# Expert layers on 512 tokens at a time: transposed float32r products, sums on GpSimd

## The chip, the cores and the metric

The kernel runs on the 8 cores of one Trainium2 chip, one row of the batch on each; the cores don't exchange anything. The metric is the device time in microseconds of the slowest core, the median of the runs.

## The reference

`x` is 8 x 1024 x 128. It is layer-normalized, and the output is `x` plus two branches of the normalized `xn`:

```python
# branch 1: attention with fast weights, 16 heads of 64, in 16 chunks of 64 tokens
q, k, v = silu(xn @ Wq.T), silu(xn @ Wk.T), xn @ Wv.T
# for each chunk, from the states W_in, W_out of each head:
p_q = softmax(q @ W_in.T);  o = p_q @ W_out          # over the 64 inner units
p = softmax(k @ W_in.T);  a = v @ W_out.T;  s = sum(p * a)
W_in  = w_in_rate  * W_in  + lr_in  * k.T @ (p * a - p * s)
W_out = w_out_rate * W_out + lr_out * p.T @ v
# rates are chunk means of sigmoids of xn;  branch 1 is o @ Wo.T
# branch 2: 8 experts, each token keeps the experts of top probability 0.8
prob = softmax(xn @ Wr + br);  gate = prob * keep
h = relu(xn @ W1[e] + b1[e])                          # 128 -> 512
y = h @ W2[e] + b2[e]                                 # 512 -> 128
branch2 = sum over e of gate[:, e] * y
```

## The kernel before

All engines follow one schedule, written out by hand. A **unit** is one chunk of 64 tokens and one quad of 4 heads: 16 chunks x 4 quads = 64 units, in **slots** 0 to 65. In slot r PE makes, for unit r, the product of the states with the output weights and with q and k (`b_zm`, map and z); VectorE takes the maxima (`nmax`), ScalarE the exponentials (`ez`) and copies the map (`out_map`), VectorE the reciprocals (`erec`), GpSimd the probabilities (`pz`). In slot r + 1 PE makes `a`, transposes k, v and the probabilities into `b_ag`, ScalarE copies `p_tok`, GpSimd decays the states. In slot r + 2 PE makes the gradients and VectorE adds them to the states. The state product of slot r + 1 waits for the exponentials and the map of slot r, and for the states of four units before. Every eight units a tile of 128 tokens of attention is complete: two slots of the eight (odd chunk, odd quads) hold `attend`, half a tile each, into `b_y`, and VectorE adds it to `res`.

Other work is put behind these steps in each slot's queue. From slot 3 to slot 50, q/k (odd slots) or v (even slots) of the next step of 256 tokens are projected. For these and for the experts' first layer, operands are split in a high and a low float32r part, and `mm3` adds three products (high x high, high x low, low x high). Weights arrive in a ring of two buffers; ScalarE makes the high part (`split_hi`), GpSimd the low one (`split_lo`), one weight block of 512 columns in each of slots 1 to 8.

The experts run from slot 3. `up(i)`, i = 0 to 63, is half a first layer of one expert on a step of 256 tokens: two `mm3` of 256 columns into `b_up`, and two relus with bias by ScalarE into `hbuf`. `down(i)` is the second layer of one expert on a tile of 128 tokens, four float32 products of 128 columns (each runs as two half-passes in the trace) with hbuf as the stationary operand, so the result has the tokens on the partitions, and the gate is a scalar of each partition: VectorE multiplies and adds into `res` (`add_expert`, L1004). down(i - 2) stands behind up(i) in the same slot. The second bias goes through attention's group: `attend` ends with products of the transposed gates `gateT` with `b2_s`, both padded to 128 rows with zeros. Slots 61, 62 and 63 take two ups.

In PE's queue a slot is: state products, a, gradients, attend, transposes, projection, one-off work (second half's transposes and router), up, down. In ScalarE's: two exponentials, p_tok, two exponentials, map copy, one-off work, tanh or v copy, relu, split. In GpSimd's: decay, pz, one-off gate steps, split. The second half of the tokens (group 1) gets its layernorm in slots 10 to 16, its transposes in 17, its router and rates from 19 to 34.

Line 608 is the helper `mm` that issues every ordinary matmul, so rows are told apart by their tiles. Lines 524 (relu), 530 (exponential), 569 (map), 503 (tanh), 438 (pz), 429 (decay), 401 (split_lo), 1037 (nmax), 1004 (add_expert) and 382 (stores) are the ones used below.

Of the kernel before, what the change touches and what calls it, by code (L numbers as in the profile page):

```python
# [19 lines left out]
def build(nc, x, wqT, wkT, wvT, w1, w2, b2, front_pack, row_pack, state_pack, woT, out):  # L20
# [17 lines left out]
    GC = GTOK // CHUNK  # L38
    PARTS = ((0, 2), (2, GT), (GT, TILES))
# [5 lines left out]
    with ctx:  # L45
# [61 lines left out]
        gate = sb("gate", [P, TILES, E])  # L107
        gateT = sb("gateT", [P, L])
# [22 lines left out]
        hbuf = sb("hbuf", [P, 2, FT, TOK])  # L131
# [19 lines left out]
        split_load = [sem(f"split_load{n}") for n in range(6 + E)]  # L151
# [3 lines left out]
        out_load = sem("out_load")  # L155
        consts_set = sem("consts_set")
        zeros_set = sem("zeros_set")
# [60 lines left out]
        ZEROS = 2  # L218
# [11 lines left out]
        SPLIT += [(w1[e], [t[:, e] for t in w1_s]) for e in range(E)]  # L230
        QKV_SPLITS = 6
        VECTOR_SPLITS = 1
# [7 lines left out]
        FFN_SLOT = 3  # L240
        PROJ_SLOT = 3
        UPS = STEPS * E * 2
        FULL = (STEPS - 1) * STEP_UNITS + PROJ_SLOT
        EXTRA = 1
        SLOTS = UNITS + 2

        def ups_by(slot):

            left = UPS - (UNITS - FFN_SLOT)
            return min(max(slot - FFN_SLOT, 0) + max(left - EXTRA * max(UNITS - slot, 0), 0), UPS)  # L250

# [3 lines left out]
        def ys_at(slot):  # L255

            return [i - 2 for i in ups_at(slot) if i >= 2] + ([UPS - 2, UPS - 1] if slot == UNITS else [])

# [18 lines left out]
        LN_AT = {(10, 3): 0, (11, 1): 1, (11, 2): 2, (12, 1): 3, (14, 1): 4, (14, 2): 5, (15, 1): 6, (15, 2): 7, (16, 1): 8}  # L277
        RATE_AT = {(20, 3): 0, (21, 1): 1, (21, 2): 2}
        GATES_AT = ({(1, 1): 0, (1, 2): 1, (2, 1): 2, (2, 2): 3, (2, 3): 4, (3, 1): 5, (5, 1): 9, (5, 2): 10, (5, 3): 11,
                     (6, 0): 12},  # L280
                    {(26, 1): 0, (26, 2): 1, (27, 1): 2, (27, 2): 3, (28, 1): 4, (28, 3): 5, (30, 3): 9, (31, 1): 10,
                     (31, 2): 11, (31, 3): 12})

        GUESS_SLOT = 12
        POOL_GATES_SLOT, POOL_GATE_LINKS = (4, 29), (6, 7, 8)

        SIDE_READ_BY = [(rates_ready, 1), (rates_ready, 1), (tanh_lr_ready, 2), (rates_ready, 2)]
# [10 lines left out]
        def y_bank(i):  # L298

            return b_up if i == UPS - 1 else b_exp  # L300

# [22 lines left out]

        def ffn_of(i):

            return i // (2 * E), i // 2 % E, i % 2
# [13 lines left out]
        def _(eng):  # L341
# [28 lines left out]
            eng.wait_ge(zeros_set, 1)  # L370
            for dst, src in ((w2_s[:], w2.rearrange("e (t f) d -> f e t d", f=P)), (b2_s[0:E], b2)):
                eng.dma_start(dst, src).then_inc(out_load, 16)
            load_x(1)
            for n in range(LANDED + RING, len(SPLIT)):
                load_weights(n)


            for tile in range(TILES):
                step, t = divmod(tile, 2)
                eng.wait_ge(y_used, (step + 1) * 2 * E - 1 + t)  # L380
                eng.wait_ge(attn_added, tile + 1)
                eng.dma_start(out[tile * P:(tile + 1) * P], res[:, tile]).then_inc(out_stored, 16)
# [223 lines left out]
        def _(eng):  # L606
# [546 lines left out]
```

## Time and profile before

| | |
|---|---|
| median of 3 runs | 280.21 us (280.07 to 281.07) |
| the profiled execution | 279.6 us, span of its slowest core 277.7 us |
| spans of the eight cores | 274.6 to 277.7 us |
| PE busy | 261.0 us, 94% |
| ScalarE, VectorE, GpSimd busy | 198.8, 181.3, 100.6 us |

The span reaches from the first to the last instruction of the slowest core; the device time holds some 2 us around it. PE is TensorE's matmuls, whose ends are modelled; DVE is VectorE, ACT ScalarE, POOL GpSimd, SPq the queue of SyncE, which issues the transfers. A row with xN merges N instructions. An instruction may begin before the one ahead of it on its engine has ended, so the distance of two starts, not the duration, tells what one costs its engine.

### The profile page before, as it was taken

The numbers are of one execution on the slowest core, as the hardware profiler recorded it, in microseconds if no ns is written. First come the engines' busy times: TensorE is split into PE (matmuls) and PEld (weight loads), VectorE is DVE, ScalarE is ACT, GpSimd is POOL, SyncE is SP. The second block draws the span as 40 slices with busy tenths as digits, with TensorE's granted clock in tenths as the row PEclk, the third lists the DMA queues.
The fourth block names the chain that finished last, engine by engine and source line by source line (L and its number), as shares of the span: only waits on it lengthen the run. The fifth ranks groups of instructions, "written<-read, shape, count | busy, mean of one in ns | idle before, by whom it ended". The sixth has DMA issues, their size and how long they took to land.

```text
span 277.7 us, 11108 instructions; the slowest of 8 cores (274.6 to 277.7 us)
## 1 busy us (share of the span) xinstructions
PE 261.0 (94%) x4168; PEld 237.6 (86%) x4168; DVE 181.3 (65%) x786; ACT 198.8 (72%) x862; POOL 100.6 (36%) x152
## 2 busy tenths in 40 slices
PE   4759688999999999999999999999999999999996
PEld 3438587899999989999989989999999999999995
DVE  3714778758867868666678657677767677667422
ACT  2745888878877788667877767677767777777761
POOL 3432559554422323232254223223333234224210
PEclk9968999999999999999999999999999999999999
DMA  6998002200000000000000000000000000000000
GB/s 179 230 283 251 3 2 78 78 2 5 4 2 2 4 4 19 2 6 4 0 5 1 2 4 13 10 4 2 4 2 4 2 2 22 5 2 2 4 2 19
DMA packets 7876, 8.82 MB, mean 32 GB/s; under 512 B 2632, under 2 KB 4880, under 8 KB 7824
## 3 DMA queue, kind: packets, MB, share of 16 engines
q1 hardware_dynamic: 7600, 7.87, 10.5%
q8 instruction: 34, 0.56, 0.8%
q10 hardware_dynamic: 224, 0.24, 0.3%
q14 instruction: 18, 0.15, 0.2%
HBM read 7.59 MB, written 0.52 MB: 29 GB/s over the span
## 4 chain that ended last, share of the span: by engine, by line
PE 87%; ACT 3%; SPq 3%; DMA 3%; DVE 2%; issue 1%; DVEq 0%
PE b_exp L608 21%; PE b_up L608 15%; PE b_zm L608 14%; PE b_proj L608 11%; PE b_y L608 8%; PE b_ag L608 7%; PE b_ag L824 5%; DMA wo_s<-in_woT 3%; PE b_ag L828 2%; PE b_ag L825 2%; SPq L360 2%; ACT ez L530 2%; SPq L350 1%; DVE nmax L1037 0%; DVE qkT L989 0%
## 5 line engine op out<-in xcount | busy, mean ns | idle before, releaser
L530 ACT ACTIVATE ez<-b_zm,nmax 128x64 f32<-128x64 f32 x256 | 78.7, 319 | 50.6 <-DVE nmax L1037 50.5
L438 POOL TENSOR_TENSOR pz<-ez,erec 128x256 f32<-128x256 f32 x64 | 39.6, 618 | 125.7 <-DVE erec L1082 125.6
L608 PE MATMUL b_exp<-w_s,hbuf 128*128 128x128 f32 x504 | 66.9, 275 | 0.2 <-issue 0.2
L608 PEld LDWEIGHTS b_exp<-w_s,hbuf 128*128 128x128 f32 x504 | 61.6, 191 | 0.8 <-issue 0.6
L1037 DVE TENSOR_REDUCE nmax<-b_zm 128x4 f32<-128x256 f32 x64 | 27.1, 424 | 43.7 <-PE b_zm L608 43.5
L530 ACT ACTIVATION_READ_ACCUMULATOR ez<-b_zm,nmax 128x1 f32 x256 | 53.6, 209 | 0.0
L524 ACT ACTIVATE hbuf<-b_up,front_s 128x256 f32<-128x256 f32 x112 | 48.9, 513 | 0.7 <-PE b_up L608 0.7
L429 POOL TENSOR_TENSOR states<-states,rates 128x256 f32<-128x256 f32 x60 | 37.5, 625 | 27.2 <-PE b_ag L608 25.2
L1052 DVE TENSOR_TENSOR kv<-b_ag,rates 128x256 f32<-128x256 f32 x60 | 25.4, 424 | 17.9 <-PE b_ag L825 15.6
L608 PE MATMUL b_zm<-wo_s,states 64*64 64x128 f32 x512 | 29.0, 296 | 7.4 <-DMA wo_s<-in_woT 3.6
L608 PE MATMUL b_up<-xnT_hi,w_hi 128*128 128x256 f32 x112 | 32.5, 290 | 0.0
L608 PE MATMUL b_up<-xnT_hi,w_lo 128*128 128x256 f32 x112 | 31.5, 281 | 0.0
L608 PE MATMUL b_up<-xnT_lo,w_hi 128*128 128x256 f32 x112 | 31.3, 280 | 0.0
L1059 DVE CUSTOM_DVE_ANT_0 pa_tok<-b_ag,p_tok 128x64 f32<-128x64 f32 x120 | 22.1, 222 | 11.6 <-ACT p_tok L561 11.5
L1076 DVE SCALAR_TENSOR_TENSOR g_tok<-b_ag,s_tok,p_tok 128x64 f32<-128x64 f32 x120 | 28.2, 276 | 0.0
L608 PEld LDWEIGHTS b_zm<-wo_s,states 64*64 64x64 f32 x512 | 13.7, 132 | 15.4 <-issue 4.7
L608 PE MATMUL b_zm<-qkT,states 64*64 64x128 f32 x512 | 26.1, 271 | 0.0
L569 ACT ACTIVATE out_map<-b_zm 128x256 f32<-128x256 f32 x64 | 25.9, 405 | 0.0
L1071 DVE TENSOR_TENSOR states<-states,b_ag 128x256 f32<-128x256 f32 x60 | 25.0, 416 | 0.0
L561 ACT ACTIVATE p_tok<-b_ag 128x128 f32<-128x128 f32 x60 | 16.7, 278 | 10.9 <-PE b_ag L828 10.9
L1004 DVE SCALAR_TENSOR_TENSOR res<-b_exp,gate,res 128x128 f32<-128x128 f32 x63 | 21.6, 342 | 3.0 <-PE b_exp L608 2.9
L989 DVE SCALAR_TENSOR_TENSOR qkT<-tanh_s,b_proj 128x512 f32<-128x512 f32 x28 | 19.2, 685 | 4.7 <-ACT tanh_s L503 4.7
(152 smaller groups left out, 611.6 us busy)
## 6 DMA issues: line engine op xcount, KB each, us to landing
raw_ring<-in_w SPq DMA_DIRECT2D x6, 256.0 KB, 2.7
res<-in_x SPq DMA_DIRECT2D x2, 256.0 KB, 4.3
qkT<-in_wqT SPq DMA_DIRECT2D x2, 256.0 KB, 5.1
qkT<-in_wkT SPq DMA_DIRECT2D x2, 256.0 KB, 5.4
qkT<-in_wvT SPq DMA_DIRECT2D x2, 256.0 KB, 6.2
states<-in_state_pack SPq DMA_DIRECT2D x8, 64.0 KB, 5.0
wo_s<-in_woT SPq DMA_DIRECT2D x1, 512.0 KB, 7.2
qkT<-in_w SPq DMA_DIRECT2D x2, 256.0 KB, 8.3
```

What stands on the lines that cost most here:

```text
L429: eng.tensor_tensor(states[:, 0:2, bs], states[:, 0:2, bs], wd_s[:, :, bs, step * SC + c].unsqueeze(3).broadcast_to([P, 2, 2, CHUNK]), ALU ...
L438: eng.tensor_tensor(pz[:, r // QUADS % 2, r % QUADS], ez[:, r % 2], erec[:, r % 2].unsqueeze(2).broadcast_to([P, 4, CHUNK]), ALU.mult).the ...
L524: op = eng.activation(hbuf[:, e % 2, ft], up_bank(i)[:, n * TOK:(n + 1) * TOK], ACT.Relu, bias=b1_s[:, e * FT + ft:e * FT + ft + 1])
L530: return eng.activation(ez[:, r % 2, n], z_ps[:, n % 2, n // 2], ACT.Exp, bias=nmax[:, r % 2, n:n + 1], accum_out=esum[:, r % 2, n:n + 1])
L569: eng.activation(out_map[:, odd, 2 * k:2 * k + 2], map_ps, ACT.Copy).then_inc(map_ready, 1)
L608: return eng.matmul(o, a, b, start=start, stop=stop, **kw)
L1004: eng.scalar_tensor_tensor(res[:, tile], y_bank(i)[:, 0:D], gate[:, tile, e:e + 1], res[:, tile], ALU.mult, ALU.add).then_inc(y_used, 1)
L1037: eng.tensor_reduce(nmax[:, r % 2].rearrange("p (a b) -> p b a", b=2), z_ps, AX.X, ALU.max, negate=True)\
L1052: eng.tensor_tensor(kv[:, r % 2].rearrange("p a s d -> p (a s) d"), kv_ps.rearrange("p (a d) -> p a d", d=CHUNK), lr_s[:, k, :, step * SC ...
L1059: op = eng.tensor_tensor_reduce(out=pa_tok[:, h], in0=a_ps[:, h], in1=p_tok[:, r % 2, h], scale=1.0, scalar=0.0, op0=ALU.mult, op1=ALU.add ...
L1071: eng.tensor_tensor(blocks, blocks, grad_ps.rearrange("p h i d -> p i h d"), ALU.add).then_inc(state_ready, 1)
L1076: op = eng.scalar_tensor_tensor(g_tok[:, r % 2, h], a_ps[:, h], s_tok[:, r % 2, h:h + 1], p_tok[:, r % 2, h], ALU.subtract, ALU.mult)
```

## The change

- The second layer is split in float32r parts like the first and made transposed. An up is now one block of 128 hidden units of one expert on a group of 512 tokens: three products of 512 columns. `down(i)` takes block i of one expert: the weights are stationary, the hidden block moves, three products of 512 columns accumulate in `b_exp` over four downs. There are again 64 of each.
- ScalarE does both relus of an up from the same bank over all 512 tokens, one in full float32 (`h_full`), one as the rounded high part; GpSimd subtracts them for the low part (`lo_h`). down(i - 3) stands behind up(i): the layers are three units apart, in a ring of three.
- With tokens on the columns, the gate needs its row on all partitions. The transposed gates are stored to memory and each expert's row is loaded broadcast over 128 partitions (`gate_cols`, a ring of three). After an expert's four downs VectorE does (result + second bias) x gate over 512 tokens, GpSimd sums the experts in `ffnT`, PE transposes the sum of each group at its end (slots 58 and 64), VectorE adds it to `res`.
- Only half of the experts' weights are held at a time; the order is experts 0-3 for group 0, then group 1, then 4-7 for both. The second half is loaded and split in slots 27, 28, 31, 32, 35, 36, 39 and 40; slots 1 to 8 split four first and four second layers.
- The bias products and zero fills are gone. One up per slot runs from slot 4, two in slots 51 to 56. Group 1's layernorm, router and gates move to slots 2 to 20, and GpSimd's three gate steps stand in three slots. Stores of tiles 0 to 3 and 4 to 7 wait for their group's add.

```diff
-            return min(max(slot - FFN_SLOT, 0) + max(left - EXTRA * max(UNITS - slot, 0), 0), UPS)
+            return min(max(slot - FFN_SLOT, 0) + min(max(slot - EXTRA_SLOT, 0), EXTRAS), UPS)
...
+            return [i - LAG for i in ups_at(slot) if i >= LAG] + (list(range(UPS - LAG, UPS)) if slot == first_done else [])
...
-        T_SLOT, LOGITS_SLOT, ROUTE_SLOT = 17, 19, 25
-        SPREAD_SLOT = (1, 26)
-        EXP_SLOT = (1, 26)
-        GATE_T_SLOT = (7, 34)
+        T_SLOT, LOGITS_SLOT, ROUTE_SLOT = 9, 11, 12
+        SPREAD_SLOT = (1, 18)
+        EXP_SLOT = (1, 13)
+        GATE_T_SLOT = (7, 20)
...
+            def sum_expert(q):
+                g, e = expert_of(q)
+                if e == 0:
+                    return
+                eng.wait_ge(y_used, q + 1)
+                eng.tensor_tensor(ffnT[:, g], ffnT[:, g], gated[:], ALU.add).then_inc(ffnT_ready, 1)
+
+            def lo_h(i):
+
+                eng.wait_ge(h_ready, i + 1)
+                if i >= LAG:
+                    eng.wait_ge(down_mm, i - LAG + 1)
+                eng.tensor_tensor(h_s[1][:, i % LAG], h_full[:, i % LAG], h_s[0][:, i % LAG].bitcast(F32), ALU.subtract)\
+                    .then_inc(h_lo_ready, 1)
...
+                for i in ups_at(slot - 1):
+                    lo_h(i)
+                for q in experts_at(slot - 1):
+                    sum_expert(q)
...
-                if i // 2 >= 2:
-                    eng.wait_ge(y_mm, 2 * (i // 2) - 2)
-                for n in range(2):
-                    ft = 2 * half + n
-                    op = eng.activation(hbuf[:, e % 2, ft], up_bank(i)[:, n * TOK:(n + 1) * TOK], ACT.Relu,
-                                        bias=b1_s[:, e * FT + ft:e * FT + ft + 1])
+                if i >= LAG:
+                    eng.wait_ge(h_lo_ready, i - LAG + 1)
+                if i >= LAG:
+                    eng.wait_ge(down_mm, i - LAG + 1)
+                for dst in (h_full[:, i % LAG], h_s[0][:, i % LAG]):
+                    op = eng.activation(dst, up_bank(i)[:], ACT.Relu, bias=b1_s[:, e * FT + ft:e * FT + ft + 1])
                 op.then_inc(h_ready, 1)
...
-                for n in range(2):
-                    f0 = (2 * half + n) * P
-                    op = mm3(up_bank(i)[:, n * TOK:(n + 1) * TOK], [w[:, e, f0:f0 + P] for w in w1_s], xnT_s,
-                             slice(step * TOK, (step + 1) * TOK))
-                op.then_inc(up_mm, 1)
+                mm3(up_bank(i)[:], [w[:, e % HELD, ft * P:(ft + 1) * P] for w in w1_s], xnT_s,
+                    slice(g * GTOK, (g + 1) * GTOK)).then_inc(up_mm, 1)
...
+                eng.wait_ge(h_lo_ready, i + 1)
+                w_hi, w_lo = [w[:, e % HELD, ft * D:(ft + 1) * D] for w in w2_s]
+                h_hi, h_lo = [t[:, i % LAG] for t in h_s]
+                mm(b_exp[:], w_hi, h_hi, start=ft == 0, stop=False)
+                mm(b_exp[:], w_lo, h_hi, start=False, stop=False)
+                mm(b_exp[:], w_hi, h_lo, start=False, stop=ft == FT - 1).then_inc(down_mm, 1)
...
-                if part == 1:
-                    for odd, n in halves():
-                        tok = slice((2 * tile + odd) * CHUNK, (2 * tile + odd + 1) * CHUNK)
-                        op = mm(b_y[n, 0:D], gateT[:, tok], b2_s[:], start=False)
...
+                eng.scalar_tensor_tensor(gated[:] if e else ffnT[:, g], b_exp[:], b2_s[:, e:e + 1],
+                                         gate_cols[:, q % GATE_RING], ALU.add, ALU.mult).then_inc(y_used, 1)
```

## Rows read from the trace of the kernel before

**Rows 1.** The page's span and its part 1, busy time of each engine.

```profile
span 277.7 us, 11108 instructions; the slowest of 8 cores (274.6 to 277.7 us)
...
PE 261.0 (94%) x4168; PEld 237.6 (86%) x4168; DVE 181.3 (65%) x786; ACT 198.8 (72%) x862; POOL 100.6 (36%) x152
```

**Rows 2.** Windows (stretch, length, busy by engine, granted clock, DMA share, GB/s).

```profile
17.20:23.20 6.00, 5.99 (x31) 3.84 (x32) 2.57 (x6) 2.64 (x11) 0.61 (x1) 0.50 1.01 290
...
30.00:60.00 30.00, 26.13 (x454) 24.05 (x454) 22.57 (x93) 24.16 (x101) 19.47 (x25) 1.00 0.13 37
60.00:140.00 80.00, 79.97 (x1359) 73.95 (x1360) 57.91 (x263) 60.84 (x272) 27.27 (x43) 1.00 0.02 5
...
225.00:277.00 52.00, 50.16 (x812) 46.25 (x810) 28.78 (x131) 35.19 (x163) 14.77 (x24) 1.00 0.03 8
```

**Rows 3.** Timeline of PE, slots 49 and 50 (start, duration, engine, line).

```profile
218.43 0.45 PE L608 MATMUL b_zm<-wo_s,states 64*64 64x128 f32 x8
...
219.65 0.27 PE L828 MATMUL b_ag<-front_s,pz 128*128 128x128 f32 x1
...
220.47 0.28 PE L608 MATMUL b_up<-xnT_hi,w_hi 128*128 128x256 f32 x1
...
220.59 0.28 PE L608 MATMUL b_up<-xnT_lo,w_hi 128*128 128x256 f32 x1
...
221.18 1.06 PE L608 MATMUL b_exp<-w_s,hbuf 128*128 128x128 f32 x8
...
222.16 0.45 PE L608 MATMUL b_zm<-wo_s,states 64*64 64x128 f32 x8
...
225.54 0.45 PE L608 MATMUL b_zm<-wo_s,states 64*64 64x128 f32 x8
```

**Rows 4.** Timeline of PE at 18 us, products of 256 columns at half clock.

```profile
18.65 0.41 PE L608 MATMUL b_up<-xnT_lo,wq_hi 128*128 128x256 f32 x1
18.86 0.41 PE L608 MATMUL b_up<-xnT_hi,wq_lo 128*128 128x256 f32 x1
```

**Rows 5.** The chain that ended last, pieces of attention's products (start, duration).

```profile
175.98 1.02 PE b_y L608 x16
...
184.11 1.24 PE b_y L608 x20
...
206.69 1.02 PE b_y L608 x16
```

**Rows 6.** Timeline of the other engines in slot 49.

```profile
219.17 0.43 DVE L1037 TENSOR_REDUCE nmax<-b_zm 128x4 f32<-128x256 f32 x1 [0.92 <-PE b_zm L608]
...
219.63 0.32 ACT L530 ACTIVATE ez<-b_zm,nmax 128x64 f32<-128x64 f32 x1 [0.90 <-DVE nmax L1037]
...
220.96 0.40 ACT L569 ACTIVATE out_map<-b_zm 128x256 f32<-128x256 f32 x1
...
221.22 0.63 ACT L503 ACTIVATE tanh_s<-b_proj 128x512 f32<-128x512 f32 x1
...
221.70 0.88 ACT L524 ACTIVATE hbuf<-b_up,front_s 128x256 f32<-128x256 f32 x2
221.79 0.61 POOL L438 TENSOR_TENSOR pz<-ez,erec 128x256 f32<-128x256 f32 x1 [1.84 <-DVE erec L1082]
```

**Rows 7.** The page's part 5, groups (count, busy us, mean ns, idle before, releaser).

```profile
L438 POOL TENSOR_TENSOR pz<-ez,erec 128x256 f32<-128x256 f32 x64 | 39.6, 618 | 125.7 <-DVE erec L1082 125.6
...
L524 ACT ACTIVATE hbuf<-b_up,front_s 128x256 f32<-128x256 f32 x112 | 48.9, 513 | 0.7 <-PE b_up L608 0.7
```

**Rows 8.** Groups of POOL by form, a weight's low part.

```profile
L401 POOL TENSOR_TENSOR w_lo<-raw_ring,w_hi 128x512 fp32r<-128x512 f32 x6 | 7.7, 1278 | 2.9 <-ACT w_hi L458 2.9
```

**Rows 9.** Timeline of the last ten microseconds, all engines.

```profile
267.84 0.45 PE L608 MATMUL b_zm<-wo_s,states 64*64 64x128 f32 x8
...
274.82 1.23 SPq L382 DMA_DIRECT2D out<-res  x2
275.33 0.35 DVE L1004 SCALAR_TENSOR_TENSOR res<-b_up,gate,res 128x128 f32<-128x128 f32 x1 [0.54 <-PE b_up L608]
```

More of the change, by code:

```diff
@@ L150, in build @@
         row_load = sem("row_load")
-        split_load = [sem(f"split_load{n}") for n in range(6 + E)]
+        split_load = [sem(f"split_load{n}") for n in range(6 + 2 * E)]
         w_in_load = sem("w_in_load")
@@ L229, in build @@
                  for w, parts in ((wqT, wq_s), (wkT, wk_s), (wvT, wv_s))]
-        SPLIT += [(w1[e], [t[:, e] for t in w1_s]) for e in range(E)]
+        SPLIT += [(w, [t[:, e % HELD] for t in parts]) for e in range(E)
+                  for w, parts in ((w1[e], w1_s), (w2[e].rearrange("(t f) d -> f t d", f=P), w2_s))]
         QKV_SPLITS = 6
+        HELD_FREE_SLOT = 27
         VECTOR_SPLITS = 1
@@ L296, in up_bank, with ffn_bank, sums_before, gateT_bank @@
             return b_proj if i > FULL - FFN_SLOT and (i - FULL + FFN_SLOT) % 2 else b_up
-        def y_bank(i):
-            return b_up if i == UPS - 1 else b_exp
+        def ffn_bank(g):
+            return b_exp if g else b_y
+        def sums_before(q):
+            return sum(expert_of(n)[1] > 0 for n in range(q))
+        FFN_SUMS = [sums_before(1 + max(q for q in range(GROUPS * E) if expert_of(q)[0] == g)) for g in range(GROUPS)]
+        def gateT_bank(g):
+            return b_y if g else b_exp
         def unit_of(r):
@@ L601, in _ @@
                     relu(i)
-                if 1 <= slot <= E:
-                    split_hi(QKV_SPLITS + slot - 1)
+                for n in splits_at(slot):
+                    split_hi(n)
         @block.tensor
@@ L651, in transpose_gates @@
                 eng.wait_ge(gate_chain, (g + 1) * GATE_LINKS)
-                eng.wait_ge(y_used, len([i for n in range(GATE_T_SLOT[g]) for i in ys_at(n)]))
+                if g:
+                    eng.wait_ge(rates_ready, 2)
+                else:
+                    eng.wait_ge(first_vT_ready, QUADS)
                 for t in range(GT):
-                    op = eng.transpose(b_exp[0:E, t * P:(t + 1) * P], gate[:, g * GT + t], id_s)
+                    op = eng.transpose(gateT_bank(g)[0:E, t * P:(t + 1) * P], gate[:, t], id_s)
                 op.then_inc(gateT_mm, 1)
@@ L733, in attend, with transpose_ffn @@
+            def transpose_ffn(g):
+                eng.wait_ge(ffnT_ready, FFN_SUMS[g])
+                if g == 0:
+                    eng.wait_ge(attn_added, TILES - 1)
+                for t in range(GT):
+                    op = eng.transpose(ffn_bank(g)[:, t * P:(t + 1) * P], ffnT[:, g, t * P:(t + 1) * P], id_s)
+                op.then_inc(ffn_mm, 1)
             def attend(tile, part):
@@ L857, in _ @@
                         spread_rates(g)
-                ups, ys = ups_at(slot), ys_at(slot)
+                ups, downs = ups_at(slot), downs_at(slot)
                 for i in ups[:1]:
                     up(i)
-                for i in ys[:1]:
+                for i in downs[:1]:
                     down(i)
@@ L864, in _ @@
                     up(i)
-                    down(i - 2)
-                if not ups:
-                    for i in ys[1:]:
-                        down(i)
+                for i in downs[1:]:
+                    down(i)
+                if slot in FFN_ADD_SLOT:
+                    transpose_ffn(FFN_ADD_SLOT.index(slot))
         @block.vector
@@ L1041, in _ @@
                 small_work(slot, 0)
-                for i in ys_at(slot - 1)[-1:]:
-                    add_expert(i)
+                for q in experts_at(slot - 1):
+                    gate_expert(q)
                 if learns(r := slot - 1):
```

219 lines of the change are left out of this document (132 added, 87 removed).

## The prediction

> **What bounds the kernel now.** I read the page first: it gives the span and each engine's busy time [rows 1]. TensorE (PE) is at work 94% of the span and nothing else is near it; ScalarE (ACT) has 72%, GpSimd (POOL) 36%. The sum below is made against the span, 277.7 us; the program that was profiled took 279.6 us, so 1.9 us lie around it, and the median of the runs is 0.6 us above that. The windows come next, because a share of the whole hides stages [rows 2]: from 60 us to 140 us PE is busy for 79.97 of 80 us, from 225 us on for 50.16 of 52, but between 30 and 60 us it idles 3.9 us. So the long middle is PE's alone: there every nanosecond taken off PE counts until another engine takes its place. Then the timeline of one slot, to price PE's work [rows 3] and to see what the others do meanwhile [rows 6].
>
> A slot runs from one state product (b_zm<-wo_s) to the next: 218.43 to 222.16 = 3.73 us with a q/k projection, 222.16 to 225.54 = 3.38 with a v projection [rows 3]. A tile's attention adds 1.02 us in one slot and 1.24 in another of every eight [rows 5], and eight slots take 206.69 - 175.98 = 30.71 us, which is 4 x 3.73 + 4 x 3.38 + 1.02 + 1.24.
>
> **Up.** An up is six products of 256 columns 0.118 us apart [rows 3]: 0.71 us. It becomes three of 512. No 512-column f32r product is in the trace. From below it costs its streaming: at half clock 256 columns are 0.21 us apart [rows 4], exactly 256 columns at 1.2 GHz, so 0.213 us for 512 at 2.4 GHz. From above it costs twice the 0.118 us, 0.236. Since nothing is added at half clock, the extra 0.011 at full clock looks like a floor per instruction and not a cost per column; I take 0.216. Up: 0.65, gain 0.06.
>
> The Trainium skill (TensorE: Matmul & The Clock Gate, Back-to-back issue gap) gives an isolated gap of columns over 2.4 GHz plus about 2.5 ns. By that 512 columns take 216 ns, but 256 should take 109 and the row has 118, so the trace agrees only in part.
>
> **Down.** Eight half-passes (four float32 products) begin at 221.18 and the next slot at 222.16, of which about 0.09 is the change of shape: 0.90 us [rows 3]. It becomes three f32r products of 512 columns: 0.65, gain 0.25. There are 64 ups and 64 downs before and after, so 64 x (0.06 + 0.25) = 19.8 us.
>
> **Second bias.** Its four matmuls are 1.24 - 1.02 = 0.22 us per tile [rows 5], eight tiles: 1.8 us gone. Eight float32 transposes of the sum come, four before each of two adds; I price one as a half-pass (0.11) and 0.1 for each change of shape: 1.1 us more. PE's work falls by 19.8 + 1.8 - 1.1 = 20.5 us. Were PE the bound everywhere the span would be 257.2 us. The rest is what is given back.
>
> **ScalarE.** Two relus of 256 columns take 0.88 us, one 0.513, so the second begins 0.36 after the first [rows 6, 7]. From out_map (256 columns, next start 0.26 later) to tanh (512, 0.48 later) 256 more columns cost 0.22. Two relus of 512 thus hold ScalarE 2 x 0.58 = 1.16 us. Also new: relu(i) waits for down(i-3), which PE issues last in the same slot. Its modelled end lies 0.08 us after the next slot's start [rows 3], so relu starts at about +0.12 and frees ScalarE at +1.28. Behind it in the queue stands exp of the next slot, which now starts at +1.20 [rows 6] (219.63 against 218.43). From exp's start the map needs 1.33 + 0.41 us and the next slot starts 0.05 later: 1.79. The loop is 1.28 + 1.79 = 3.07 us. PE's new slots are 3.73 - 0.31 = 3.42 and 3.38 - 0.31 = 3.07, 1 us more with attention. So ScalarE just fits, for nothing, and any more on it shows.
>
> It does show where the second half of the expert weights is split, in slots 27, 28, 31, 32, 35, 36, 39 and 40. Each split puts about 0.55 us between the relus and exp, loop 3.6 us, against 3.42 or 3.07: about 0.2 four times and 0.55 twice, 1.9 us.
>
> **GpSimd.** It gets 64 low parts and 14 sums of 512 columns and 8 further splits, 1.28 us each [rows 8], to the decay and pz, 0.62 each, of every slot (pz [rows 7], the decay has its shape). In a plain slot that is 2.53 of 3.07 to 3.42 us: room. But work queued between one pz and the next delays that pz, whose transpose PE wants 1.22 us into the following slot (219.65 after 218.43 [rows 3]). Today pz starts 3.36 us into the slot (221.79 [rows 6]); with a little more latency it ends at 4.05, 0.6 us ahead of need. One sum more (next pz at 4.43 instead of 3.44) uses that up and costs 0.2 in the three plain slots it hits; sum and split together (slots 31, 35, 39) cost 0.5, 0.8, 0.5. Together 2.4 us. Bounds for splits and sums on both engines: nothing if the slack holds, 22 x 0.65 = 14 us if each shows at half its length.
>
> **VectorE** changes 64 products of 0.34 us for 16 of about 0.69 and two adds; it stays far from the bound. The gate rows' trip to memory and back and the broadcasts have 12 us or more ahead of their first reader and cost nothing; uncovered they would be some 5 us once.
>
> **Ahead of slot 9.** PE idles here anyway [rows 2]; taking PE work out gives little. The second half's layernorm moves into slots 2 to 8, and GpSimd has state, pz, low part and weight split (3.8 us) in slots 6 to 8. Part of today's idle is attention waiting for GpSimd behind its three gate steps, now spread over three slots; I let this and the new load cancel. With one up and two downs fewer and no gain in length, 3.4 us of PE's saving and work are idle (bounds 1 and 6).
>
> **The last slots.** Slots 51 to 56 take two ups and two downs: 3.42 - 0.70 + 1.30 = about 4.0, GpSimd 1.25 + 2.56 + half a sum = 4.4, so GpSimd's 26.6 us against PE's 26. Slots 57 to 61 hold too little for PE (2.7 us): they go by the loop without relu, 1.20 + 1.79 = 2.99, and the sum behind two low parts in slot 57 makes one late pz, 1.2 us. In slot 62 down(63) waits for its low part, queued behind pz: 5.4 us instead of 3.6. Now PE's last ups and downs cover the final latency: from 267.84 to the last VectorE instruction at 275.33 [rows 9]. After, that cover is gone: exp, pz (+3.4), GpSimd's last sum (+4.7), attention, transposes (+5.5), one 512-column add, and then four stores that could not start before. At 0.45 to 0.6 us per issue and 1.6 to land this ends about 10 us after the last state product, as today (9.9) though 5.6 us of PE's work have left it. Together about 8.9 us of idle more than before (bounds 5 and 13).
>
> **Sum.** 257.2 + 3.4 (start) + 1.9 + 2.4 (splits, sums) + 8.9 (end) - 0.7 (waits around the old gate slots that go) = 273.1 us span; + 1.9 + 0.6 = 275.6 us.
>
> **Rivals.**
> 1. GpSimd in the way: its queue is in order, and each of its 22 added sums and splits delays a pz by most of what exceeds the slack. Now it idles 64% [rows 1], which speaks against; its place between two pz's speaks for. At 0.65 each, 14 - 4.3 = 10 us more: 285; it decides (slower than before) from 0.45 us each. Chance 0.17, about 281 to 285.
> 2. The relu's wait for down: should two relus hold ScalarE 1.46 us (no overlap, 2 x 0.73), the loop is 3.37 and the plain v slots and the last ones lose 0.3, the weight slots more: 4 to 5 us, 280, no change. Chance 0.15.
> 3. PE's cost per column stays as it is for 256 (0.236): 384 x 0.020 = 7.7 us more, 283. For it speaks only the doubled row; against it the half-clock rows. Chance 0.08.
> 4. The end and start stay covered and most of PE's saving is kept: 266 to 270. It needs the low parts and sums never to be waited for. Chance 0.13.
> 5. A lower granted clock under the denser f32r stream. The middle shows 1.00 now, with all eight cores at work [rows 2]; the 0.50 of 17.2 to 23.2 us followed an idle of PE, and each 1% less would cost about 2.4 us. Chance 0.02. The Trainium skill (TensorE: Matmul & The Clock Gate, Part 1, the note on a peak-current limiter) has dense products on three cores of a die run at 13/16 clock; that would be some 55 us more, and today's 1.00 does not agree.
>
> The forecast has 0.45. A measurement of this kernel tells about 0.5% (1.4 us) from no change. Faster by more: nearly all of the forecast, rival 4: 0.57. Within: what is left near 280, mostly rival 2: 0.18. Slower: rivals 1, 3, 5 and a part of 2: 0.25. The likeliest case alone spans 270 to 279; the range for 8 in 10 reaches to rivals 4 and most of 1 to 3: 267.5 to 283.
>
> **What would show it.** Products of 512 columns 0.216 us apart in up and down; plain slots 3.07 and 3.42 us; relu released by PE's down, exp released by ScalarE's own queue; PE waits for pz (POOL) in the transposes of slots 32 to 41 and 59; DMA and GpSimd at the very end. PE busy falls to about 241 us. I am wrong if PE waits for GpSimd in ordinary slots, if exp starts later than 1.3 us into a plain slot, or if PE's 512-column spacing is nearer 0.236.

## The result, and the profile after

The change made the kernel slower: 296.18 us median (295.11 to 297.44, 4 runs) against 280.14 (279.94 to 281.07, 4 runs) on the same chip, ratio 1.0568 with a 95% interval of 1.0518 to 1.0618. The forecast was 275.6 us with a range of 267.5 to 283.0: wrong in sign and outside the range. Medians here are of all runs; ratios and intervals leave out the runs in which the cores of one die were slower at a lower granted clock.

The page of the kernel after, its span and its part 1, to lay beside [rows 1]:

```profile
span 295.4 us, 10074 instructions; the slowest of 8 cores (289.8 to 295.4 us)
...
PE 257.1 (87%) x3632; PEld 202.5 (69%) x3632; DVE 174.0 (59%) x740; ACT 230.1 (78%) x870; POOL 203.2 (69%) x236
```

PE has 536 instructions fewer and still is busy for 257.1 us, only 3.9 less than before (the forecast had about 241); its idle time went from 16.7 us to 38.3. GpSimd's work has doubled, from 100.6 to 203.2 us. What PE waited for (engine and operation waiting, what released it: us in total, times, longest):

```profile
PE b_exp L699 <- POOL h_lo L484: 9.7, 6, 1.8
...
PE b_zm L699 <- ACT out_map L660: 4.0, 7, 1.0
PE b_y L699 <- POOL pz L521: 3.1, 2, 2.8
...
PE b_ag L923 <- POOL pz L521: 2.3, 5, 0.9
```

The first row is new: the second layer waits for the low part of h, six times. The windows of the end say where (columns as in [rows 2]); the first stretch is slots 51 to 56, the next 57 to 61:

```profile
60.00:140.00 80.00, 79.27 (x1223) 64.19 (x1223) 56.77 (x241) 71.76 (x280) 57.49 (x69) 1.00 0.11 36
...
223.60:262.30 38.70, 30.40 (x367) 22.57 (x366) 14.23 (x66) 25.17 (x85) 26.11 (x28) 0.96 0.07 22
262.30:279.10 16.80, 15.06 (x239) 11.00 (x239) 10.91 (x46) 14.58 (x59) 12.61 (x16) 1.00 0.06 18
```

The same six slots before, from the same view of the kernel before:

```profile
225.50:246.30 20.80, 20.66 (x380) 19.08 (x378) 13.70 (x67) 15.18 (x74) 7.39 (x12) 1.00 0.03 10
```

In the long middle PE is still busy for 79.27 of 80 us, at the full clock (1.00, the 2.4 GHz level). In slots 51 to 56 it idles 8.3 of 38.7 us. Here is the time by slots, from one state product (b_zm<-wo_s) to the next, on a core whose clock did not fall in slots 0 to 8 (core 3 of both kernels), in us:

| slots | before | after | difference | forecast for after |
|---|---|---|---|---|
| start of the span to slot 0 | 16.8 | 19.5 | +2.7 | |
| 0 to 8 | 40.1 | 41.1 | +1.0 | |
| 9 to 50 | 165.4 | 159.2 | -6.1 | 154.9 |
| 51 to 56 | 20.8 | 38.7 | +17.9 | 26.6 |
| 57 to 61 | 16.5 | 16.8 | +0.3 | 16.2 |
| 62 | 5.0 | 5.7 | +0.7 | 5.4 |
| 63 and the rest | 9.9 | 10.6 | +0.7 | 10 |
| span | 274.6 | 291.6 | +17.0 | |

(Forecast, 9 to 50: before's 165.4, less 42 x 0.31 for up and down, less 1.1 for the bias in five tiles, plus 4.3 for splits and sums, less 0.7 for the old gate slots.) The six slots from 51 on took 17.9 us more than before; all the rest nets to about -1.

**One ordinary slot.** Timeline of PE, slots 49 and 50 of the kernel after, to lay beside [rows 3]:

```profile
216.85 0.45 PE L699 MATMUL b_zm<-wo_s,states 64*64 64x128 f32 x8
...
218.90 0.39 PE L699 MATMUL b_up<-xnT_hi,w_hi 128*128 128x512 f32 x1
...
219.36 0.40 PE L699 MATMUL b_up<-xnT_hi,w_lo 128*128 128x512 f32 x1
...
219.59 0.40 PE L699 MATMUL b_exp<-h_hi,w_hi 128*128 128x512 f32 x1
...
220.37 0.45 PE L699 MATMUL b_zm<-wo_s,states 64*64 64x128 f32 x8
...
223.59 0.45 PE L699 MATMUL b_zm<-wo_s,states 64*64 64x128 f32 x8
```

From 218.90 to 219.59 lie three products: 0.23 us each, where I had taken 0.216. The q/k slot takes 3.52 us (forecast 3.42) and the v slot 3.22 (3.07); before they took 3.73 and 3.38. The other engines in slot 49, to lay beside [rows 6]:

```profile
217.04 0.69 ACT L616 ACTIVATE h_full<-b_up,front_s 128x512 f32<-128x512 f32 x1 [0.39 <-PE b_exp L699]
...
217.36 1.28 POOL L484 TENSOR_TENSOR h_lo<-h_full,h_hi 128x512 fp32r<-128x512 f32 x1
...
217.62 0.68 ACT L616 ACTIVATE h_hi<-b_up,front_s 128x512 fp32r<-128x512 f32 x1
...
218.19 0.32 ACT L621 ACTIVATE ez<-b_zm,nmax 128x64 f32<-128x64 f32 x1
...
220.36 0.61 POOL L521 TENSOR_TENSOR pz<-ez,erec 128x256 f32<-128x256 f32 x1 [1.13 <-DVE erec L1178]
```

Two relus hold ScalarE 1.15 us (217.04 to 218.19; forecast 1.16), behind the down, and exp starts 1.34 us into the slot (forecast 1.28, before 1.20; my own mark for "wrong" was 1.3). GpSimd idles 1.13 us before pz: in an ordinary slot it is no bound. The low part stands behind pz in its queue, and that harms nobody here: its down comes three slots after the up.

**One of the last slots.** Timeline of slot 52 of the kernel after:

```profile
227.43 0.68 ACT L616 ACTIVATE h_hi<-b_up,front_s 128x512 fp32r<-128x512 f32 x1
...
228.04 0.45 PE L699 MATMUL b_zm<-wo_s,states 64*64 64x128 f32 x8
...
228.87 1.28 POOL L477 TENSOR_TENSOR ffnT<-ffnT,gated 128x512 f32<-128x512 f32 x1
...
230.11 0.63 POOL L512 TENSOR_TENSOR states<-states,rates 128x256 f32<-128x256 f32 x1
...
231.55 0.61 POOL L521 TENSOR_TENSOR pz<-ez,erec 128x256 f32<-128x256 f32 x1 [0.81 <-DVE erec L1178]
...
232.12 2.50 POOL L484 TENSOR_TENSOR h_lo<-h_full,h_hi 128x512 fp32r<-128x512 f32 x2
...
233.44 0.50 PE L699 MATMUL b_exp<-h_hi,w_hi 128*128 128x512 f32 x1 [1.82 <-POOL h_lo L484]
...
234.34 0.45 PE L699 MATMUL b_zm<-wo_s,states 64*64 64x128 f32 x8
```

Two ups and two downs share a slot here. "Three units apart" is then only one slot for the second down: in slot 52 it reads the low part of the first up of slot 51. The relu of that up ended at 228.1 (its row is the first of these). GpSimd is done with the decay at 230.7, then stands for 0.81 us before pz, because pz is next in its queue and wants the reciprocals. Only then follow two low parts, the first done at about 233.4, and PE has stood for 1.82 us. The slot takes 6.30 us instead of the 4.0 to 4.4 that the forecast had. Slots 53 to 56 have the same wait and take 6.54, 8.19, 6.29 and 6.91.

Slots 54 and 56 both hold attention, and yet 54 is 1.28 us longer: there the clock fell. The window of slot 54 on this core (core 5) and on core 6:

```profile
240.88:249.07 8.19, 6.77 (x72) 5.34 (x71) 2.02 (x10) 4.38 (x14) 4.68 (x6) 0.83 0.01 3
...
239.26:246.16 6.90, 5.49 (x72) 4.11 (x71) 2.03 (x10) 4.27 (x14) 4.88 (x6) 1.00 0.02 4
```

On every core of this kernel the granted clock went to 0.50 (the 1.2 GHz level) for 3.4 us, once or twice in slots 51 to 56, eleven times in all. Each time it fell within 1.5 us of the moment at which PE resumed after standing 1.8 us for a low part. Slots of two ups without a fall take 6.29 us, with attention 6.91, which makes 37.1 us for the six slots; the eight cores took 37.4 to 39.6. In the kernel before no core's clock fell there.

### The profile page after: what moved, and what is told of

It is laid out like the page before. It is cut to its first block, busy times and chain, and to the rows that moved or that the text cites. A ratio compares the mean times of both kernels' runs of the same rounds, so it can differ in the third digit from the quotient of the medians.

```text
span 295.4 us, 10074 instructions; the slowest of 8 cores (289.8 to 295.4 us)
## 1 busy us (share of the span) xinstructions
PE 257.1 (87%) x3632; PEld 202.5 (69%) x3632; DVE 174.0 (59%) x740; ACT 230.1 (78%) x870; POOL 203.2 (69%) x236
## 4 chain that ended last, share of the span: by engine, by line
PE 40%; POOL 24%; issue 20%; DVE 4%; ACT 4%; SPq 4%; DMA 2%; POOLq 0%; ACTq 0%; DVEq 0%
POOL h_lo L484 10%; PE b_up L699 7%; PE b_exp L699 7%; PE b_y L699 6%; PE b_zm L699 6%; POOL states L512 5%; PE b_proj L699 5%; POOL pz L521 5%; PE b_ag L699 3%; SPq L407 2%; DMA wo_s<-in_woT 2%; POOL ffnT L477 2%; PE b_ag L919 2%; ACT ez L621 2%; POOL w_lo L469 2%
## 5 line engine op out<-in xcount | busy, mean ns | idle before, releaser
L621 ACT ACTIVATE ez<-b_zm,nmax 128x64 f32<-128x64 f32 x256 | 79.6, 329 | 10.9 <-DVE nmax L1133 10.7
L484 POOL TENSOR_TENSOR h_lo<-h_full,h_hi 128x512 fp32r<-128x512 f32 x64 | 81.6, 1279 | 0.0
L621 ACT ACTIVATION_READ_ACCUMULATOR ez<-b_zm,nmax 128x1 f32 x256 | 56.6, 222 | 0.0
L616 ACT ACTIVATE h_full<-b_up,front_s 128x512 f32<-128x512 f32 x56 | 39.0, 697 | 11.8 <-PE b_exp L699 10.6
L616 ACT ACTIVATE h_hi<-b_up,front_s 128x512 fp32r<-128x512 f32 x56 | 38.8, 693 | 0.0
L699 PE MATMUL b_exp<-h_hi,w_hi 128*128 128x512 f32 x64 | 26.2, 409 | 9.7 <-POOL h_lo L484 9.7
L1172 DVE SCALAR_TENSOR_TENSOR g_tok<-b_ag,s_tok,p_tok 128x64 f32<-128x64 f32 x120 | 28.2, 276 | 0.0
L660 ACT ACTIVATE out_map<-b_zm 128x256 f32<-128x256 f32 x64 | 26.5, 414 | 0.0
L699 PE MATMUL b_exp<-h_lo,w_hi 128*128 128x512 f32 x64 | 25.2, 395 | 0.0
L699 PE MATMUL b_exp<-h_hi,w_lo 128*128 128x512 f32 x64 | 25.2, 393 | 0.0
L699 PE MATMUL b_up<-xnT_hi,w_hi 128*128 128x512 f32 x56 | 23.6, 421 | 0.0
```

Source lines behind the costliest of these rows:

```text
L484: eng.tensor_tensor(h_s[1][:, i % LAG], h_full[:, i % LAG], h_s[0][:, i % LAG].bitcast(F32), ALU.subtract)\
L616: op = eng.activation(dst, up_bank(i)[:], ACT.Relu, bias=b1_s[:, e * FT + ft:e * FT + ft + 1])
L621: return eng.activation(ez[:, r % 2, n], z_ps[:, n % 2, n // 2], ACT.Exp, bias=nmax[:, r % 2, n:n + 1], accum_out=esum[:, r % 2, n:n + 1])
L660: eng.activation(out_map[:, odd, 2 * k:2 * k + 2], map_ps, ACT.Copy).then_inc(map_ready, 1)
L699: return eng.matmul(o, a, b, start=start, stop=stop, **kw)
L1172: op = eng.scalar_tensor_tensor(g_tok[:, r % 2, h], a_ps[:, h], s_tok[:, r % 2, h:h + 1], p_tok[:, r % 2, h], ALU.subtract, ALU.mult)
```

## The experiments

Theory A in the expectations is this: the loss of the last slots is the order of GpSimd's queue, a low part wanted one slot after its up and made behind that slot's pz. Each expectation names what it is held against. Ratios are to the kernel before on the same chip; 0.01 is 2.8 us.

**The low part first.** From slot 52 on it goes ahead of pz.

```diff
+        LOW_FIRST = 52
...
+                for i in ups_at(slot - 1) if slot >= LOW_FIRST else []:
+                    lo_h(i)
                 if live(r := slot):
...
-                for i in ups_at(slot - 1):
+                for i in ups_at(slot - 1) if slot < LOW_FIRST else []:
                     lo_h(i)
```

> From slot 52 on GpSimd makes the low parts of the last slot's ups ahead of pz instead of behind it; nothing else moves. Theory A (in a slot with two ups the second down needs a low part that GpSimd makes only in the same slot, behind pz, so PE waits 1.8 us for it and the next state product stands behind that down): slots 52 to 56 fall from 6.3 us (8.2 with attention) to about 4.5, PE's wait for h_lo nearly goes, 8 to 12 us less than the changed kernel, ratio to before 1.01 to 1.03. Theory B (two ups a slot are simply too much work for GpSimd and ScalarE): order doesn't matter, less than 2 us. Theory C (relu's wait for down sets these slots): less than 2 us too.

Measured: 282.83 us, ratio 1.0085 (1.0052 to 1.0119), so 0.0483, some 13.5 us, of the 5.7% went with the order of two instructions, more than the 8 to 12 us that I expected. Slots 51 to 56 take 28.2 us instead of 38.7, 57 to 61 take 16.0 and slot 62 4.0 instead of 5.7. Its window of slots 51 to 56, its wait for the low part, and slot 52 in its timeline:

```profile
221.90:250.10 28.20, 27.76 (x367) 21.64 (x366) 14.24 (x66) 24.99 (x85) 26.30 (x28) 1.00 0.10 30
```

```profile
PE b_exp L702 <- POOL h_lo L485: 0.4, 1, 0.4
```

```profile
228.99 2.54 POOL L485 TENSOR_TENSOR h_lo<-h_full,h_hi 128x512 fp32r<-128x512 f32 x2
...
230.34 0.50 PE L702 MATMUL b_exp<-h_hi,w_hi 128*128 128x512 f32 x1 [0.44 <-POOL h_lo L485]
...
231.47 0.63 POOL L524 TENSOR_TENSOR pz<-ez,erec 128x256 f32<-128x256 f32 x1
```

GpSimd does the same work (26.30 against 26.11 us) in 10.5 us less. It was never short of time: it stood waiting in front of pz with the low parts queued behind. The clock didn't fall in slots 51 to 56 on any of the eight cores, so about 1.6 of the 10.5 us (38.7 less 37.1) are falls that followed PE's waits and went with them; the other 8.9 are the wait.

**The late ups spread** over slots 51 to 61, with the low part behind pz as in the change.

```diff
+        LATE_UPS = (2, 2, 1, 2, 1, 2, 2, 1, 2, 1, 1)
...
-            return min(max(slot - FFN_SLOT, 0) + min(max(slot - EXTRA_SLOT, 0), EXTRAS), UPS)
+            return max(min(slot, EXTRA_SLOT) - FFN_SLOT, 0) + sum(LATE_UPS[:max(slot - EXTRA_SLOT, 0)])
```

> The six slots with two ups are spread over slots 51 to 61 (2,2,1,2,1,2,2,1,2,1,1) instead of 51 to 56. Theory A: a slot of two waits for a low part only where the slot before it has two as well, twice instead of five times, and the single slots now carry work where PE idled: 6 to 9 us less than the changed kernel. Theory B: the same work in the same slots, each slot of two stays near 6.3 us: within 2 us.

Measured: 289.76 us, 1.0355 (1.0281 to 1.0428), some 6 us better than the change. Slots 51 to 56 take 27.7 us, but 57 to 61 now 21.6: the late low part is back in slots 52 and 57 (6.30 and 6.60 us, the second with a fall of the clock), just where two slots of two ups follow each other, so that a down reads a unit whose up was in the slot before. PE's waits for GpSimd in those two slots:

```profile
231.49 0.50 PE L700 MATMUL b_exp<-h_hi,w_hi 128*128 128x512 f32 x1 [1.83 <-POOL h_lo L485]
254.74 0.50 PE L700 MATMUL b_exp<-h_hi,w_hi 128*128 128x512 f32 x1 [1.83 <-POOL h_lo L485]
```

The wait goes with this distance; the slots of two ups that stand alone, 54 and 59, don't have it. Small waits for a low part, 0.17 and 0.48 us, come in slots 60 and 61. Slot 62, with the last downs, takes 6.01 us.

**Both together.**

> Low parts first and the six slots with two ups spread over 51 to 61. With the wait for low parts gone, a slot of two costs about 4.2 us and a single one 3.2 wherever it stands; the single slots hold 0.3 us of idle each either way. Theory A: within 1.5 us of the kernel with the low parts first, and 5 to 8 us faster than the spread alone, whose five waits for low parts go.

Measured: 283.44 us, 1.0100 (1.0034 to 1.0167): as the low part first alone. With the order mended, spreading adds nothing.

**Up in two halves.** The change, with each up as two groups of 256 columns, as before.

```diff
-                mm3(up_bank(i)[:], [w[:, e % HELD, ft * P:(ft + 1) * P] for w in w1_s], xnT_s,
-                    slice(g * GTOK, (g + 1) * GTOK)).then_inc(up_mm, 1)
+                for n in range(2):
+                    op = mm3(up_bank(i)[:, n * TOK:(n + 1) * TOK], [w[:, e % HELD, ft * P:(ft + 1) * P] for w in w1_s],
+                             xnT_s, slice(g * GTOK + n * TOK, g * GTOK + (n + 1) * TOK))
+                op.then_inc(up_mm, 1)
```

> Each up's three products of 512 columns are six of 256 again, everything else as changed. If a 512-column f32r product costs twice a 256-column one (0.231 in the changed trace against 2 x 0.118), the time is that of the changed kernel within 1 us and the plain slots grow by 0.01 to 0.03 us. If 512 columns had brought the 0.216 of the forecast, it would be 1 us or more slower in the slots 9 to 50 alone.

Measured: 295.97 us, 1.0554 (1.0498 to 1.0611), no difference from the change (slots 9 to 26: 69.7 against 69.6). The halves begin 0.12 us apart (218.98, 219.10, 219.22, 219.34, 219.46, 219.58), so six take what three of 512 take. The longer product saves next to nothing per column.

**The second layer's parts in bfloat16**, on the kernel with the low part first (less precision in the second layer, all else as it was).

```diff
-        w2_s = [sb("w2_hi", [P, HELD, FT * D], F32R), sb("w2_lo", [P, HELD, FT * D], F32R)]
+        w2_s = [sb("w2_hi", [P, HELD, FT * D], BF16), sb("w2_lo", [P, HELD, FT * D], BF16)]
...
-        h_s = [sb("h_hi", [P, LAG, GTOK], F32R), sb("h_lo", [P, LAG, GTOK], F32R)]
+        h_s = [sb("h_hi", [P, LAG, GTOK], BF16), sb("h_lo", [P, LAG, GTOK], BF16)]
```

> On the kernel with the low parts first: the two parts of the hidden block and of the second layer's weights are bfloat16 instead of float32r (less precision in the second layer), same shapes and counts. If the 0.231 us of a 512-column product belong to the float32r kind, the downs' products stand 0.216 us apart and the ups' stay at 0.231, and 64 x 3 x 0.015 = 2.9 us go where PE is the bound, about 2 in all. If 0.231 is PE's rate here for any 512-column product (a clock a little under 2.4 GHz under this load), both stay at 0.231 and the time is within 1 us.

Measured: 280.36 us, 0.9974 (0.9939 to 1.0008), 3.1 us better than its parent. PE's timeline of one up and one down:

```profile
215.53 0.40 PE L703 MATMUL b_up<-xnT_hi,w_hi 128*128 128x512 f32 x1
215.77 0.40 PE L703 MATMUL b_up<-xnT_lo,w_hi 128*128 128x512 f32 x1
216.00 0.40 PE L703 MATMUL b_up<-xnT_hi,w_lo 128*128 128x512 f32 x1
216.24 0.39 PE L703 MATMUL b_exp<-h_hi,w_hi 128*128 128x512 bf16 x1
216.47 0.38 PE L703 MATMUL b_exp<-h_hi,w_lo 128*128 128x512 bf16 x1
216.69 0.38 PE L703 MATMUL b_exp<-h_lo,w_hi 128*128 128x512 bf16 x1
```

The f32r products begin 0.23 to 0.24 us apart. The second bf16 product follows the first after 0.227 us and the third the second after 0.216 (medians over all downs; float32r: 0.233 and 0.230). So the extra is of the float32r kind, not of the length. Slots 9 to 50 take 158.1 us instead of 159.2, less than the 42 x 3 x 0.015 = 1.9 that my price gave them. Slots 51 to 62 take 1.3 us less; GpSimd's low part, 1.16 instead of 1.28 us, may help there.

**A ring of four** for both parts of h (h_full in two buffers), on the kernel with the low part first, so that relu(i) waits for down(i-4), long done. (A first form, on the change itself and with h_full in four buffers too, did not build: SBUF had no room left for `ffnT`, so it gave no time.)

```diff
+        H_RING, FULL_RING = 4, 2
...
-                if i >= LAG:
-                    eng.wait_ge(h_lo_ready, i - LAG + 1)
-                if i >= LAG:
-                    eng.wait_ge(down_mm, i - LAG + 1)
+                if i >= FULL_RING:
+                    eng.wait_ge(h_lo_ready, i - FULL_RING + 1)
+                if i >= H_RING:
+                    eng.wait_ge(down_mm, i - H_RING + 1)
```

> On the kernel with the low parts first: the rounded and low parts get a ring of four and the full hidden block a ring of two, so relu(i) waits for down(i-4), a slot old, and no longer for PE's last work of its own slot. Theory A (PE sets the plain slots, ScalarE has just room): exp starts 0.1 us earlier, the time falls by 0 to 2 us, in the slots with a weight split. Theory C (ScalarE's wait for b_exp, some 15 to 20 us in all, is on the path): 5 us or more less.

Measured: 280.15 us, 0.9973 (0.9932 to 1.0015), 3 us better than its parent, a little more than expected. The relu's wait for down, 11.0 us in 26 times in the parent, is gone from ScalarE's waits. Slots 9 to 50 take 157.7 us instead of 159.2 (the v slot 3.18 instead of 3.22, slots 28 and 36, with a weight split, 3.34 instead of 3.74). So rival 2's wait was real and cost 1.5 us in the middle, not its 4 to 5. The other half of the gain is not shown to be the ring's. It lies mostly at the two ends, where the clock differed: slots 0 to 8 take 41.1 us on all cores here and 41.1 to 43.8 in the parent, and the last stretch 9.4 to 10.2 against 9.4 to 10.6; the parent's 9.4 is of core 7, whose clock was at 0.50 there for 0.3 us only.

**The sums on VectorE** at the end of its slot, on the kernel with the low part first. The lines removed are of GpSimd's loop, the lines added of VectorE's.

```diff
-                for q in experts_at(slot - 1):
-                    sum_expert(q)
...
+                for q in experts_at(slot - 1):
+                    sum_expert(q)
```

> On the kernel with the low parts first: the 14 sums of experts go from GpSimd (1.28 us each) to VectorE (about 0.7 each). If the sums' place between two pz's costs what the forecast gave (0.2 in three plain slots, more with a split, some at the end), 1.5 to 4 us less; if GpSimd's slack holds, within 1 us; if VectorE's own chain suffers, up to 2 us more.

Measured: 286.73 us, 1.0224 (1.0134 to 1.0314): 3.9 us slower than its parent, where I had expected a gain. All the sums of this kernel (duration min/median/max in ns), and one of them in the timeline with what stood beside it:

```profile
L1099 DVE TENSOR_TENSOR ffnT<-ffnT,gated x14: 659/1224/1704, 91.0 to 275.1; 128x512 f32<-128x512 f32 x14
```

```profile
167.17 1.29 POOL L478 TENSOR_TENSOR h_lo<-h_full,h_hi 128x512 fp32r<-128x512 f32 x1
...
167.29 1.70 DVE L1099 TENSOR_TENSOR ffnT<-ffnT,gated 128x512 f32<-128x512 f32 x1
...
168.92 0.41 DVE L1134 TENSOR_REDUCE nmax<-b_zm 128x4 f32<-128x256 f32 x1
```

Alone the sum takes 0.66 us. Begun just behind a low part it takes 1.70, the rest of the low part and then its own time, and nmax, which releases exp, starts at 168.92 instead of about 167.5. Slots 20, 36 and 44 grow from 3.83, 3.75 and 3.23 us to 4.73, 4.51 and 4.49; slots 51 to 56 gain 0.7 us. At the end of VectorE's slot the sums are worse placed than on GpSimd; another place in VectorE's queue was not tried.

**The kernel before without its second-bias products** (the second bias is left out).

```diff
-                if part == 1:
-                    for odd, n in halves():
-                        tok = slice((2 * tile + odd) * CHUNK, (2 * tile + odd + 1) * CHUNK)
-                        op = mm(b_y[n, 0:D], gateT[:, tok], b2_s[:], start=False)
```

> The kernel before with the products of the transposed gates and the second bias left out of attention's group, so the second bias is missing from its output. By the forecast's term each tile saves 0.22 us: 1.5 to 1.8 us less than before, ratio 0.994. If these products ran beside other work: no change.

Measured: 277.56 us, 0.9933 (0.9889 to 0.9976): 1.9 us, where the term said 1.8.

**Low parts first everywhere**, on the ring of four (LOW_FIRST = 5 instead of 52).

> Low parts first with the ring of four, and from slot 5 on, not only from 52, the low part stands ahead of pz in GpSimd's queue. Theory A (in single slots the low part is wanted two slots later, so only what stands between two pz's matters): pz is less often late in slots 5 to 8, 20, 36 and 37; 0 to 2 us less. Rival (the low part waits for the relu and delays pz): 2 us or more slower.

Measured: 283.64 us, 1.0084 (1.0054 to 1.0114), 3.1 us slower than its parent. Slot 6 takes 6.68 instead of 4.74 us, 2.4 of it at half clock (5.96 on core 5, where the clock held in that slot), and slots 27 to 42 61.7 instead of 59.9, with no fall. Where the down is three slots after the up the low part can wait, and pz, whose transpose PE wants early in the next slot, can't.

**The last slots rearranged**, on the ring of four (ups of slots 51 to 62: 2, 2, 1, 2, 1, 2, 1, 1, 2, 1, 1, 1), and the same with low parts first everywhere.

> Low parts first and the ring of four; the last 17 ups spread over twelve slots, 51 to 62 (2,2,1,2,1,2,1,1,2,1,1,1), so that the last downs run in slot 63, where PE waits for the last probabilities with 3.6 us of work in 10. Theory A (PE's work that stood in the bounded slots moves under the final latency): one slot of two less and the single downs hidden, 1.5 to 3 us less than the ring of four alone, ratio to before about 0.99. Rival (the last expert's gate, sum, transposes and add then end later and become the tail): no gain or up to 1.5 us more.

> Both of the last two changes together. If they are independent, their gains add: 2 to 4 us less than the ring of four alone, ratio to before 0.985 to 0.995.

Measured: 281.03 us, 0.9980 (0.9955 to 1.0006), and 282.81, 1.0069 (1.0037 to 1.0101). The first gains nothing: slots 51 to 56 take 27.1 instead of 28.1 and slot 62 3.4 instead of 4.0, but 57 to 61 16.9 instead of 15.9 and the rest 10.5 instead of 9.4 to 10.2. The work has only moved. The second pays slot 6 (6.59 to 7.20) and slots 27 to 42 (61.7) again.

**The best together:** ring of four, low part first in the last slots, second layer in bfloat16.

> Low parts first from slot 52, ring of four, and the second layer's operands in bfloat16 parts (less precision in the second layer): the three changes that helped, together. If they are independent, 2.5 to 3.5 us less than with float32r parts and 2 us less than bfloat16 parts in the ring of three: ratio to before 0.985 to 0.99, faster than both kernels. If PE is no longer what the ring of four bought back, 0.995.

Measured: 278.11 us, 0.9899 (0.9850 to 0.9947): 1.0% faster than the kernel before, with a second layer in less precise parts than the change has. Its page:

```profile
span 276.0 us, 10074 instructions; the slowest of 8 cores (272.1 to 276.0 us)
...
PE 248.4 (90%) x3632; PEld 177.5 (64%) x3632; DVE 176.2 (64%) x740; ACT 229.1 (83%) x870; POOL 195.0 (71%) x236
```

In float32r the best is the ring of four, 280.15 us: the change, mended, is even with the kernel before.

## Why the prediction was wrong

**The last slots: the step that failed.** I priced slots 51 to 56 by the work of PE (26) and of GpSimd (26.6 us), as if each engine could do its share at any time in the slot. GpSimd's 26 us of work were right (26.11). But its queue is in order: the low parts stood behind a pz that stood waiting for reciprocals, and PE behind the low part. That loop sets 6.3 us a slot. I had seen this very wait in slot 62, priced at 5.4 us (measured 5.7), and had not asked in which other slots a down follows its up by one slot. The slots from 51 to 56 miss by 12.1 us. The low part first takes 10.5 of them away, 8.9 of wait and 1.6 of the clock that fell after the waits, and 13.5 us in all; the late low parts moved to other slots when the ups were spread. This is shown. Of the 1.6 us that stay, 72 products at 0.015 are 1.1.

The first rival, GpSimd in the way, had the engine and the kind of wait (order in its queue) but the wrong customers and place: it feared the 22 splits and sums of the middle, where a low part is wanted only three slots after its up.

**Up and down.** The saving was there, its size was not. I priced a 512-column float32r product at 0.216 us, reading the 0.118 at 256 columns as a floor per instruction; it measures 0.231. My rows did not give 0.216 either: with 0.011 added to each product they give 0.224, with nothing 0.213. The up fell from 0.71 to 0.69 instead of 0.65 us, and the down to 0.69 as well. Over 384 products that is 384 x 0.015 = 5.8 us, 4 of them in slots 9 to 50, whose miss is 4.3. The third rival (0.236) was thus right in its mechanism and nearly in its size, and I had given it 0.08. The up in halves and the bf16 parts show that the cost goes per column and with the kind. The Trainium skill (TensorE: Matmul & The Clock Gate, Back-to-back issue gap) gives 216 ns as the isolated gap of 512 columns, the price that I took: the bf16 products of the trace agree (0.216 and 0.227), the float32r ones don't.

**ScalarE.** Two relus at 1.15 us as priced. The wait for down ended at +0.19 and not +0.12 us, and exp starts at +1.34 and not +1.28: the v slot is 0.06 us over what PE's own products explain. The ring of four gives 1.5 us back in slots 9 to 50, so "for nothing" was slightly wrong, and my mark of 1.3 us for "wrong" was passed.

**Second bias.** Right: 1.8 forecast, 1.9 measured.

**GpSimd in the middle, splits and sums.** Slots 9 to 50 miss by 4.3 us. The products make about 4 of it, which would leave the 4.3 us that I gave splits and sums about right. But the ring of four takes 1.5 us out of the same slots, some of it where a weight is split (28 and 36), so the terms overlap and the sum may be right by luck. They weren't measured one by one.

**Ahead of slot 9.** PE's saving there goes idle, as forecast: slots 0 to 8 are 1.0 us longer. The 2.7 us ahead of slot 0 are no step of mine; that stretch varies by core, from 16.8 to 19.3 us before and from 17.7 to 19.5 after. On the slowest core slots 0 to 8 took 4.4 us longer than on core 3, and two falls of the clock to 0.50 make it up. One, which lasts until 25.2 us, is like that of [rows 2] and costs slot 0 2.8 us. The other, from 56.0 to 59.4 us, is new: it stretches slot 7 from 5.57 to 7.12 us, on two of the eight cores. How much of the median's difference these falls make is open.

**The end.** The cover of the latency is gone as forecast, and the rest from slot 63 on takes 10.6 us (forecast about 10, before 9.9). What is above the forecast is the clock: in this stretch it was at 0.50 for 3.5 to 8.1 us on each core, before for 0.2 at most, and core 7 of the kernel with the low part first, at 0.50 for 0.3 us, took 9.4. Timeline of the end of the kernel after, to lay beside [rows 9]:

```profile
284.81 0.45 PE L699 MATMUL b_zm<-wo_s,states 64*64 64x128 f32 x8
...
287.58 0.61 POOL L521 TENSOR_TENSOR pz<-ez,erec 128x256 f32<-128x256 f32 x1 [3.73 <-DVE erec L1178]
288.15 1.26 POOL L477 TENSOR_TENSOR ffnT<-ffnT,gated 128x512 f32<-128x512 f32 x1
...
290.15 1.11 PE L830 MATMUL b_exp<-front_s,ffnT 128*128 128x128 f32 x4
...
291.30 0.69 DVE L1103 TENSOR_TENSOR res<-b_exp,res 128x512 f32<-128x512 f32 x1 [0.74 <-PE b_exp L830]
292.02 1.75 SPq L452 DMA_DIRECT2D out<-res  x4
```

pz comes 2.8 us after the state product (forecast 3.4), the last sum right behind it, the transposes at +5.3 (5.5), and four stores close the span.

**The sum of it.** On core 3 the misses against the forecast are 12.1 (slots 51 to 56), 4.3 (9 to 50), 0.6, 0.3 and 0.6 (57 to 61, 62, the rest): 17.9 us. The median missed by 296.2 - 275.6 = 20.6; the other 2.7 us are put down to the start and the clock there, which is not shown by an experiment. The fifth rival, a lower clock under the denser stream, is refuted by the 1.00 of the window from 60 to 140 us. But the forecast had nothing for a clock that falls where the stream is thin. After PE's waits it fell, and that is 1.6 of the 12.1 us and the 0.6 us of the end. It shows in PE's busy time too, 252.8 us on core 3 and 257.1 on the slowest, against 247.3 to 248.5 in the ring of four.

Left open is why a float32r product takes 8% longer than its columns at the full clock while at the half clock it takes exactly its columns [rows 4].

## What to carry to other kernels

Measure the distance between a producer and its consumer in slots and in places of each engine's in-order queue, not in units of work: where a stage does two units a slot, "three units apart" can be one slot. Then ask what the producer's queue holds ahead of it, and what that waits for. An engine can be the bound of a stretch while it idles a third of it, and the cure is the order of two instructions; but the order that is right there costs 3 us over the slots where the distance is three. Where PE is made to stand, look at the granted clock behind the wait before putting a slot's whole length down to the wait. And price a product by rows of its own kind and clock: half-clock rows gave the columns, not the full-clock cost.

## What the runs showed of the hardware

At the full clock float32r products of 128x512 begin 0.231 us apart and those of 256 columns 0.118, while bfloat16 products of 512 columns begin 0.216 to 0.227 apart.

In the last slots of the kernel after, the granted clock went to 0.50 for 3.4 us eleven times on eight cores, each time within 1.5 us of the end of a wait of PE of 1.8 us. A slot with attention took 8.2 instead of 6.9 us with it. With the waits gone it did not fall there on any core.

A VectorE sum with two inputs in SBUF took 0.66 us alone and up to 1.70 us when begun just after a GpSimd subtraction of 1.28 us, which itself was then hardly longer (1.29). The other way round, a subtraction that GpSimd began 0.16 us behind such a sum took 1.72 us, and the sum 0.75. The Trainium skill (SBUF — State Buffer, Who interferes with whom) calls the port pair that the two engines share an exclusive lock and has a VectorE instruction with two SBUF inputs contend with a GpSimd instruction that reads SBUF; the trace agrees, 1.70 us being about what was left of the low part and the 0.66 of the sum.
